# One tail stage for output projection and modulation, and score units that pair maps of both row halves

**Profile.** One profiled execution on the slowest core, in us unless ns is written; L12 is line 12 of the kernel. 1 busy time (PEld: TensorE's weight loads), 2 busy tenths in 40 slices (PEclk: granted clock), 3 DMA queues, 4 the chain that ended last, 5 costly groups with the idle time before them and its releaser, 6 DMA issues. The chain is left out here.

```text
span 2185.8 us, 39791 instructions
## 1 busy us (share of the span) xinstructions
PE 2070.4 (95%) x15976; PEld 1375.7 (63%) x15976; DVE 1446.3 (66%) x2349; ACT 1020.9 (47%) x1893; POOL 245.2 (11%) x228
## 2 busy tenths in 40 slices
PE   6999979999999999999999999999769999999998
PEld 6878855555455455545555555555557888888887
DVE  6777657888888888888888887873354344443443
ACT  4433314777777777777777666666211110111100
POOL 3554520000000000000000000000001111111111
PEclk9999986999999999999999999999889999999999
DMA  5655491333333333333334645500820000000002
GB/s 208 231 188 192 180 230 27 49 50 51 51 51 51 51 48 50 45 46 45 47 50 85 124 88 103 119 18 11 329 81 30 29 29 29 29 29 0 29 1 77
DMA packets 96133, 173.74 MB, mean 79 GB/s; under 512 B 30808, under 2 KB 43896, under 8 KB 94984
## 3 DMA queue, kind: packets, MB, share of 16 engines
q1 hardware_dynamic: 95968, 171.43, 32.5%
HBM read 108.43 MB, written 61.11 MB: 78 GB/s over the span
## 5 line engine op out<-in xcount | busy, mean ns | idle before, releaser
L1227 ACT ACTIVATE att_probs<-att_scores_t 128x512 f32<-128x512 f32 x1440 | 775.7, 601 | 322.4 <-PE att_scores_t L1134 223.8
L1288 DVE TENSOR_REDUCE att_neg_tops<-att_scores 128x2 f32<-128x1024 f32 x448 | 527.2, 1220 | 66.2 <-PE att_scores L1063 36.5
L1063 PE MATMUL att_scores<-att_qk_stack 48*128 48x512 f32 (+5 forms) x1440 | 507.3, 412 | 1.0 <-DVE att_neg_tops L1288 0.8
L1116 PE MATMUL att_scores_t<-att_qk_stack 50*128 50x512 f32 (+5 forms) x1440 | 496.1, 413 | 11.0 <-ACT att_probs L1227 9.4
L1174 PE MATMUL att_out<-att_probs,att_v_stack 128*32 128x512 f32 (+3 forms) x3840 | 384.7, 495 | 23.2 <-DVEq L1339 17.8
L1116 PEld LDWEIGHTS att_scores_t<-att_qk_stack 50*128 50x128 f32 (+1 forms) x1440 | 251.3, 187 | 209.2 <-ACT att_probs L1227 148.2
L1749 PE MATMUL ps_gate_up<-ht_all,win 128*128 128x512 f32 x1536 | 365.3, 390 | 16.3 <-DVE win L1825 16.3
L1749 PEld LDWEIGHTS ps_gate_up<-ht_all,win 128*128 128x128 f32 x1536 | 289.4, 188 | 76.7 <-issue 16.5
L1291 DVE TENSOR_REDUCE att_neg_tops<-att_scores 128x8 f32<-128x1024 f32 x192 | 234.6, 1224 | 88.3 <-PE att_scores L1077 86.1
L1063 PEld LDWEIGHTS att_scores<-att_qk_stack 48*128 48x128 f32 (+1 forms) x1440 | 257.2, 190 | 26.9 <-DVE att_neg_tops L1288 9.4
L1134 PE MATMUL att_scores_t<-att_masks 64*128 64x64 bf16 (+3 forms) x2016 | 264.7, 205 | 0.0
(11 more groups left out here) (147 smaller groups left out, 2174.1 us busy)
## 6 DMA issues: line engine op xcount, KB each, us to landing
q_parts<-q_parts SPq DMA_DIRECT2D x48, 512.0 KB, 2.8
att_qk_stack<-q_parts SPq DMA_DIRECT2D x144, 128.0 KB
k_parts<-q_parts SPq DMA_DIRECT2D x24, 512.0 KB, 4.1
att_qk_stack<-k_parts SPq DMA_DIRECT2D x144, 64.0 KB
att_qk_stack<-q_parts SPq DMA_DIRECT2D x18, 512.0 KB
att_qk_stack<-k_parts SPq DMA_DIRECT2D x18, 512.0 KB
h_parts<-ht SPq DMA_DIRECT2D x16, 512.0 KB, 4.6
ht_all<-h_parts SPq DMA_DIRECT2D x2, 4096.0 KB, 23.6
```

The source lines that it names most:

```text
L1063: mm = nc.tensor.matmul(ps_s[:, bank_s + j, to:to + width], q, k, start=not (masked and part and apart(parts)), stop=not masked)
L1116: mm = nc.tensor.matmul(ps_t[:, n % BANKS, to:to + width], k, q, start=part == 0 or not apart(STEPS[s]), stop=diagonal is None)
L1227: nc.scalar.activation(probs[:, (NS * g + s) % PROBS, map_of(g, s, e)], ps_t[:, n % BANKS], ACT.Exp, scale=layer_of(g).scale).then_inc(exp ...
L1288: nc.vector.tensor_reduce(tops[:, par, maps, to], ps_s[:, bank:bank + 2], AX.X, ALU.max, negate=True).then_inc(freed, 1)
```

**Starting point.**

| what | value |
|---|---|
| time, median of three runs | 2188.16 us (2187.59 to 2189.1) |
| time of the profiled execution | 2187.41 us, span 2185.8 us |
| TensorE matmul busy | 2070.4 us, 95% of the span |
| VectorE busy | 1446.3 us, 66% |
| ScalarE busy | 1020.9 us, 47% |
| GpSimd busy | 245.2 us, 11% |
| granted TensorE clock, mean | 0.978 of full speed |

**Computes.**

```python
def attn_branch(xn):                  # differential attention, 32 heads of 16, 8 key/value heads
    a1, a2 = softmax(s1 + causal), softmax(s2 + causal)
    aw = a1 - lam_full * a2
    attn = (aw @ v) * (1.0 - LAMBDA_INIT)
    return attn @ wo.T

def ffn_branch(xn):                   # 16 heads of 32, MLP width 2048, rank 16
    attn = causal_attention(rmsnorm(xn, ln1_w)) @ Wo.T
    mod = 0.1 * tanh(attn @ A)
    h = rmsnorm(xn, ln2_w)
    gate = silu(h @ W_in.T + mod * (h @ A) @ B)
    up = h @ W_up.T
    return xn + (gate * up) @ W_down.T

x = x + attn_branch(xn) + ffn_branch(xn)
```

**Modification.** In the attention, the units that run alone (all of group 0 and the first six of group 1) take maps 0 and 2, or 1 and 3, in place of 0 and 1, or 2 and 3, and the matmuls of the two maps are issued before their masks. SyncE loads the rows of the first layer's result and the projection's weights into stack buffers that are no longer used, beside the last four groups, and GpSimd splits the weights at the end of the attention. `output_block` and `modulate_block` become one `tail_block`, in which the residual comes in four loads, and the split of the first MLP gate weights stands too. Buffers are placed by hand, some over each other, so that the clearing of the B stack waits for the turned sums and the tanh for the four copies of B.

```diff
+        ALONE = EARLY - PAIRS * LAG
+        def maps_of(g, n):
+            first = unit_of(n)[0]
+            if g == 0 or g == 1 and n < ALONE:
+                return first, first + PAIRS
+            return PAIRS * first, PAIRS * first + 1
...
+                if g == GROUPS - RING:
+                    for c in range(2):
+                        sp.wait_ge(stored[c], 16 * layers[1].first // 2)
+                    sp.wait_ge(scored_t, turned_no(g, NS - 1, MAPS - 1) + 1)
+                    for c in range(NCH):
+                        sp.dma_start(rows[:, c * TT:(c + 1) * TT], layers[0].out[:, c * TT:(c + 1) * TT].rearrange(
+                            "p t k e -> p t (k e)")).then_inc(rows_loaded, 16)
+                if g == GROUPS - RING + 1:
+                    sp.wait_ge(scored_t, turned_no(g, NS - 1, MAPS - 1) + 1)
+                    sp.dma_start(wo_raw[:], wo_src).then_inc(wo_loaded, 16)
...
+            def alone(g, n):
+                for part in range(2):
+                    for j in range(PAIRS):
+                        scores(g, n, j, part)
+                    for a in range(2):
+                        for j in range(PAIRS):
+                            score_masks(g, n, j, part, a)
...
             for n in range(UNITS_G):
-                for j in range(PAIRS):
-                    beside(None, j, (0, n))
+                alone(0, n)
             turn_rows(0)
-            for n in range(EARLY - PAIRS * LAG):
-                for j in range(PAIRS):
-                    beside(None, j, (1, n))
+            for n in range(ALONE):
+                alone(1, n)
...
+            pool.wait_ge(wo_loaded, 16)
+            nc.gpsimd.tensor_copy(wo[:, HI], wo_raw[:]).then_inc(wo_ready, 1)
+            pool.wait_ge(wo_ready, 1)
+            nc.gpsimd.tensor_tensor(wo[:, LO], wo_raw[:], f32(wo[:, HI]), ALU.subtract).then_inc(wo_ready, 1)
...
+def tail_block(...):
+        def _(sp):
+            sp.dma_start(a_raw[:], ...)
+            for c in range(NCH):
+                sp.dma_start(acc[:, c * TT:(c + 1) * TT], ...).then_inc(acc_loaded[c], 16)
+            sp.wait_ge(at_turned, 2 * KT)
+            sp.dma_start(heads_a[:], scr["heads"]).then_inc(heads_loaded, 16)
+            for n in range(2):
+                sp.dma_start(f32(ht[:, n]), scr["h"][:, n]).then_inc(h_loaded, 16)
+            for n, src in enumerate((ins["win_t"], ins["wup_t"])):
+                sp.dma_start(raw_in[:, n], ...).then_inc(in_loaded, 16)
+            sp.wait_ge(at_turned, NCH * KT)
+            sp.dma_start(b_raw[:], ins["b"]).then_inc(b_loaded, 16)
+            sp.wait_ge(b_zeroed, 1)
+            sp.wait_ge(bh_ready, 1)
+            sp.wait_ge(bl_ready, 1)
+            for n in range(4):
+                sp.dma_start(f32(bst[n * RK:(n + 1) * RK]), (f32(b_hi[:]), b_raw[:])[n % 2]).then_inc(b_placed, 16)
+            sp.wait_ge(ha_ready, NCH)
+            sp.dma_start(raw_down[:], ...).then_inc(raw_loaded, 16)
+        def _(pool):
+            nc.gpsimd.memset(f32(a_wide[:]), 0.0).then_inc(a_zeroed, 1)
+            pool.wait_ge(sum_turned, 1)
+            nc.gpsimd.memset(f32(bst[:]), 0.0).then_inc(b_zeroed, 1)
+            nc.gpsimd.memset(f32(mod[:]), 0.0).then_inc(mod_zeroed, 1)
+        def _(pe):
+            pe.wait_ge(rows_loaded, 16 * NCH)
+            turn(0)
+            pe.wait_ge(wo_ready, 2)
...
+            ha(0)
+            turn_sums()
+            for c in range(1, NCH):
+                ha(c)
+        def _(act):
+            rows_high(0)
+            rows_high(1)
...
+            rows_high(2)
+            rows_high(3)
+            nc.scalar.copy(b_hi[:], b_raw[:]).then_inc(bh_ready, 1)
+            nc.scalar.copy(win[:, 0, HI], raw_in[:]).then_inc(raw_hi, 1)
+            act.wait_ge(sum_turned, 1)
+            act.wait_ge(b_placed, 64)
+            nc.scalar.activation(m32[:], ps_y[0:RR].rearrange("p c n -> p (c n)"), ACT.Tanh).then_inc(tanh_ready, 1)
+        def _(dve):
+            split(0)
+            split(1)
+            add(0)
+            split(2)
+            sum_maps()
+            add(1)
+            split(3)
...
+            sum_groups()
+            add(2)
...
+            add(3)
+            nc.vector.tensor_tensor(win[:, 0, LO], raw_in[:], f32(win[:, 0, HI]), ALU.subtract).then_inc(raw_split, 1)
+            dve.wait_ge(tanh_ready, 1)
+            for c in range(NCH):
+                dve.wait_ge(ha_ready, c + 1)
+                nc.vector.scalar_tensor_tensor(m32[:, cols], m32[:, cols], MOD_SCALE, ps_t[0:RR, c], ALU.mult,
+                                               ALU.mult).then_inc(ha_read, 1)
+                nc.vector.tensor_copy(mod[0:RR, cols], m32[:, cols]).then_inc(mod_hi, 1)
+                nc.vector.tensor_tensor(m32[low, cols], m32[low, cols], f32(mod[low, cols]), ALU.subtract).then_inc(mod_lo, 1)
+                nc.vector.tensor_copy(mod[low, cols], m32[low, cols]).then_inc(mod_ready, 1)
```

More of the change, by code:

```diff
@@ L842, in first_layer, with attention_block @@
     return Layer(0, 2 * B * NKV, D0, 2, 1.0 / math.sqrt(D0), True, scr["q0"], scr["k0"], v, out)
-def attention_block(nc, layers, ones_rows, neg_lambda, ident, masks_dram, first_stack, first_loaded, tiles_stored):
+def attention_block(nc, layers, ones_rows, neg_lambda, ident, masks_dram, first_stack, first_loaded, tiles_stored, rows,
+                    rows_loaded, wo, wo_raw, wo_src, wo_loaded, wo_ready):
     GROUPS = layers[1].first + layers[1].groups
@@ L1204, in _ @@
             for n in range(UNITS_G):
-                for j in range(PAIRS):
-                    beside(None, j, (0, n))
+                alone(0, n)
             turn_rows(0)
-            for n in range(EARLY - PAIRS * LAG):
-                for j in range(PAIRS):
-                    beside(None, j, (1, n))
+            for n in range(ALONE):
+                alone(1, n)
             for n in range(PAIRS * LAG):
                 for j in range(PAIRS):
-                    beside((0, n // PAIRS), PAIRS * (n % PAIRS) + j, (1, EARLY - PAIRS * LAG + n))
+                    beside((0, n // PAIRS), PAIRS * (n % PAIRS) + j, (1, ALONE + n))
             for g in range(GROUPS):
@@ L1269, in maxima @@
             def maxima(g, n):
-                (h, at), par = unit_of(n), g % 2
+                at, par, (first, second) = unit_of(n)[1], g % 2, maps_of(g, n)
                 parts, to = BANKS_S[at]
                 bank = next_bank()
-                maps = slice(PAIRS * h, PAIRS * (h + 1))
+                maps = slice(first, second + 1, second - first)
                 if parts[0][4] is not None and not layer_of(g).differential:
@@ L1284, in maxima @@
                             low = nc.vector.tensor_tensor_reduce(block, block, mask_b, -1.0, LEAST, ALU.add, ALU.min,
-                                                                 tops[:, par, PAIRS * h + j, at:at + 1])
+                                                                 tops[:, par, first + j, at:at + 1])
                     low.then_inc(freed, 1)
@@ L1420, with tail_block @@
 RR = 4 * RK
-def modulate_block(nc, ins, ahead, mod, bst, ident, raw_in, raw_down, raw_loaded):
+def tail_block(nc, ins, scr, ident, rows, rows_loaded, wo, wo_ready, apart, acc, ht, mod, bst, raw_in, raw_down, a_raw, heads_a,
+               part_sum, asum, a_wide, b_raw, b_hi, m32, win, raw_loaded, raw_hi, raw_split):
     with ExitStack() as ctx:
-        def sb(name, shape, dt=F32):
-            return ctx.enter_context(nc.sbuf_tensor(name, shape, dt))
         def sem(name):
@@ L1435, in modulate_block @@
         groups = B * NH1 // MAPS
[L1436 to L1445, removed]
-        b_loaded = sem("b_loaded")
+        ps_t = psum("ps_turn", [P, KT, CH])
+        ps_y = psum("ps_y", [P, 4, CH])
+        acc_loaded = [sem(f"acc_loaded{c}") for c in range(NCH)]
+        heads_loaded = sem("heads_loaded")
+        a_loaded = sem("a_loaded")
+        b_loaded = sem("b_loaded")
+        h_loaded = sem("h_loaded")
+        in_loaded = sem("first_in_loaded")
+        at_turned = sem("at_turned")
+        at_hi = sem("at_hi")
+        at_split = sem("at_split")
+        y_ready = sem("y0_ready")
+        y_added = sem("y0_added")
         a_zeroed = sem("a_zeroed")
-        mod_zeroed = sem("mod_zeroed")
         a_hi = sem("a_hi")
         a_ready = sem("a_ready")
+        b_zeroed = sem("b_zeroed")
+        mod_zeroed = sem("mod_zeroed")
         bh_ready = sem("bh_ready")
@@ L1480, in _ @@
             nc.gpsimd.memset(f32(a_wide[:]), 0.0).then_inc(a_zeroed, 1)
-            nc.gpsimd.memset(f32(bst[:]), 0.0).then_inc(mod_zeroed, 1)
+            pool.wait_ge(sum_turned, 1)
+            nc.gpsimd.memset(f32(bst[:]), 0.0).then_inc(b_zeroed, 1)
             nc.gpsimd.memset(f32(mod[:]), 0.0).then_inc(mod_zeroed, 1)
[L1483 to L1549, removed]
@@ L1552, in head_rows @@
[L1552 to L1563, removed]
-            return ctx.enter_context(nc.semaphore(name))
-        def psum(name, shape):
```

(182 more changed lines are left out.)

55 lines of the change are left out of this document (17 added, 38 removed).

**Predicted.** Behind the attention, TensorE bounds only part of the old 101.6 us; its work summed without waits gave 20.5 us less, the first score units 3.5: 2188.2 - 20.5 - 3.5 = 2164.2, predicted as 2164.0 us, range 2156.0 to 2174.0.

**Effect.** Run time went down by 1.3%.

The changed kernel takes 2161.86 us, median of four runs (2158.04 to 2165.18), against 2188.08 us before (2187.59 to 2189.1): a ratio of 0.9871, 95% interval 0.9853 to 0.9889, so 26 us less. The profiled execution took 2165.18 us, span 2163.4 us; it is the longest of the four. The runs of the changed kernel spread over 7 us, those of the kernel before over 1.5.

The account below looks back on a forecast made before the run.

Parts of the forecast that it names:

- The tail, forecast -20.5 us: Stages behind the attention, merged: first gate matmul at 1621 instead of 1641.5, about 20.5 us less.
- The first two turns: Start of the merged stage: two turns (transposes of row chunks) of 3.7 us each on TensorE.
- The 1.2 us by which VectorE's sums were to hold back an addition: Merged stage, up to the turned sums: some 1.2 us in which VectorE's sums hold back an addition.
- The part up to the turned sums: Merged stage from about 1540: turns, four projection chunks of 11.1 us, one h·A chunk and turned sums end at 1602.
- the end of the stage: Behind the turned sums: h·A, B clearing, copies and tanh end near 1610; modulation 9 us, entry 2.5 us: 1621.
- The head, forecast -3.5 us: First score units: maps in different row halves can overlap, so perhaps 3.5 us of VectorE's waits for masked scores go.
- the 6.6 us: VectorE's waits for masked scores in the first score units, beside the 6.8 us for the very first.
- The forecast's strongest way to a slower kernel: Loads delay the last groups' row constants, merged VectorE order starves TensorE, eating 24 us and 5 more: 2193 us.

Follow-up runs that it names:

- the second trace of the kernel before: The kernel before, unaltered, executed once more with a trace: 2193.89 us.

**Why the prediction was right.**

The forecast was 2164.0 us, 24 us less than the 2188 us of the kernel before; measured were 2161.86 us, 26 us less (ratio 0.9871, interval 0.9853 to 0.9889). The main cause is the merged tail: with it alone the kernel took 2166.57 us against 2189.7 us before, and in the trace the stretch behind the attention shrank from 101.6 to 80.5 us. The new score units alone took 2182.1 us against the same 2189.7.

**The tail, forecast -20.5 us, measured -21.1 in the trace.** The forecast summed TensorE's work from a start without waits, and the trace shows that chain nearly unbroken. Transposes, projection, the first of the four chunks of h·A and the turned sums (the sums over the heads, transposed on TensorE) were put at 62 us from the stage's start; they end after 58.0. The first two turns (transposes of a chunk of rows) took 5.9 us together and not 7.4. The 1.2 us by which VectorE's sums were to hold back an addition hardly showed: the last two projection chunks took 22.39 us, against 22.02 us in the kernel before. The part up to the turned sums was thus put 4.0 us too long and, as told below, the end of the stage 2.8 us too short; that the whole came out within 0.6 us is in part luck.

**The loads.** The reading that the old stage waits for rows and weights before its first projection matmul (16.2 us against 5.9) held: with both loaded and the weights split at the start of the merged stage, the kernel took 2171.33 us, 9.5 us more than with the loads beside the last attention groups, and the stage 92.5 us in place of 80.5. So about half of the tail's gain is the loads and half the rest. The rest is read from the traces, and no run divided it further. The residual no longer holds VectorE for 12.62 us, but that wait cost TensorE little: its first and second projection chunks lay 3.0 us apart and lie 1.5 us apart now, so 1.5 us and not 12.6. TensorE's 3.27 us without work ahead of h·A are gone, and h·A runs at the full clock (11.3 us against 13.95, or 12.8 in the second trace of the kernel before). The turned sums lie between its chunks, and the first gate weights are split beforehand.

**The end of the stage.** The forecast let the clearing of the B stack, its four copies and the tanh end with the last h·A chunk, and put 9 us for the modulation and 2.5 for the entry into the MLP. The tanh ended 2.8 us behind the h·A (1607.59 against 1604.84), because it waits for the copies of B, which released it in the trace; the modulation took 9.3 and the entry 2.2 us. The sums were turned at 1596.63 and the tanh began at 1605.72: 9.1 us that lie in the order of clearing, copies and tanh. What they are worth wasn't tried.

**The head, forecast -3.5 us, was the mis-sized term.** It was taken as a part of the 6.6 us that VectorE waited for masked scores after the first unit. In every execution with the change's own score units the first row constants (ScalarE's copies of a group's row maxima) came 23.7 us behind the first score matmul, and with the old units 29.9 us behind it: 6.2 us. Maps in different halves of the partitions run at once (two matmuls in 0.80 us, against 1.22 us in the same half), so that only 2.0 of the 6.6 us of waits are left: 4.6 went and not 3.5. The first unit is ready 0.7 us sooner as well, and VectorE's 0.7 us of waits for unmasked scores are gone; the forecast had neither. By medians the head is worth 7.6 us alone and 4.7 us on top of the tail (2166.57 to 2161.86), and the tail alone 23.1 us; the two don't add up to the 26 us of the whole, but the intervals are wide enough for the trace's values.

**What no step of the forecast had** is the clock. Behind the first units TensorE runs at 1.2 GHz, and when it gets 2.4 GHz differs between executions of one program: near 356 us in one of the changed kernel that took 2158.81 us, near 373 us in another that took 2165.18 us. The same shows in the kernel before: near 365 us in 2187.41 us and near 379 us in 2193.89 us. The 6.4 us between the two executions of the changed kernel lie between the row constants of the first two groups, which are 38.4 us apart where the clock rises late and 31.9 us where it rises early. Comparing one trace with one trace therefore showed 1.0 us of the head's 5.9 left after one group, and it looked as if the change gave 4.9 us back; a second trace of each kernel shows that it doesn't. The Trainium skill, in "TensorE: Matmul & The Clock Gate", section "What's actually happening", says that the start at the lower clock varies from run to run of one kernel and costs below one per cent of a typical one. The traces agree that it varies, and between these two executions that was worth 6.4 us of 2165; what the whole stretch at the lower clock costs, no run here shows. Nor is it shown that the clock's rise spreads the runs that left no trace: one of the changed kernel took 2164.38 us at a mean granted clock of 0.981, and the fastest, 2158.04 us, had 0.981 too. The difference between forecast and measured time, 2 us, is smaller than this spread.

**The forecast's strongest way to a slower kernel** was that loads beside the last groups delay their row constants, and that VectorE's order in the merged stage starves TensorE. Neither happened: TensorE's chain was nearly unbroken, as told above, and from the row constants of the group behind which the loads were issued to those of the last group pass 100.34 us in the kernel after (1400.12 to 1500.46) and 100.36 us in the kernel before (1401.45 to 1501.81).

**What to carry to other kernels.**

Where a stage opens with loads, ask which buffers of the stage before are already free; four loads of rows and one of weights into them, with the split of the weights, were worth 9.5 us here, beside attention groups in which the DMA engines were busy 2 to 18% of the time (kernel before, 1420 to 1500 us in stretches of 20). Sum a merged stage along the engine that bounds it, from a start without waits: that came within 0.6 us here, with errors of 4.0 and 2.8 us that largely cancelled. And where TensorE runs at the lower clock in a part of the kernel, take a second trace of both kernels before a difference between two traces is put down to the change.

**What the hardware showed that was not expected.**

Two float32 score matmuls over 48 rows in different halves of the array took 0.80 us together at 1.2 GHz, one alone 0.79, two in the same half 1.22. In the first groups of the attention TensorE stayed at 1.2 GHz in stretches in which it is shown busy for 2.00 of 2.00 us (350 to 364 us in the kernel before); from the first row constants it took 19 to 37 us to reach 2.4 GHz, over eight executions of six programs. What decides it was not found: with one more matmul over 128 rows behind each of the first score units it took 19 us, a value that also occurs without.
